# One cast moved to a second copy, and the update's casts interleaved with the update

**Trace summary.** One profiled execution on the slowest core, in us unless ns is written; L12 is line 12 of the kernel. 1 busy time (PEld: TensorE's weight loads), 2 busy tenths in 40 slices (PEclk: granted clock), 3 DMA queues, 4 the chain that ended last, 5 costly groups with the idle time before them and its releaser, 6 DMA issues.

```text
span 1199.7 us, 19441 instructions; the slowest of 8 cores (1189.1 to 1199.7 us)
## 1 busy us (share of the span) xinstructions
PE 918.3 (77%) x7184; PEld 684.9 (57%) x7184; DVE 709.2 (59%) x1054; ACT 488.0 (41%) x947; POOL 22.6 (2%) x68
## 2 busy tenths in 40 slices
PE   0024554398989898989899898989898888989892
PEld 0012222176767676767667676767666666767671
DVE  1335465555757565757666675757676666767444
ACT  1014333144445343445454444444444445454442
POOL 3000000000000000000000000000000000000000
PEclk9995656599999899999999999999999999999996
DMA  7951330300010101010110101010101010100000
GB/s 248 273 180 70 141 105 1 106 1 1 1 71 23 49 10 63 19 53 36 36 44 29 67 5 64 8 70 3 71 1 71 1 71 2 71 1 36 1 36 35
DMA packets 13036, 65.27 MB, mean 54 GB/s; under 512 B 1682, under 2 KB 2706, under 8 KB 6802
## 3 DMA queue, kind: packets, MB, share of 16 engines
q1 hardware_dynamic: 10386, 47.23, 11.9%
q0 software_dynamic: 2560, 16.80, 3.3%
HBM read 47.23 MB, written 16.78 MB: 53 GB/s over the span
## 4 chain that ended last, share of the span: by engine, by line
PE 62%; DVE 16%; ACT 9%; issue 6%; DMA 5%; ACTq 0%; DVEq 0%; SPq 0%; POOL 0%; POOLq 0%
PE pb L660 29%; PE pb L684 14%; PE pb L614 6%; PE pb L619 4%; DVE ofB L399 4%; ACT h3b L711 3%; DMA scanb<-w_ret_t 2%; ACT t4b L732 2%; ACT h2b L691 2%; DMA scanb<-cn_w 2%; PE pb L386 1%; DVE xnb L790 1%; PE pb L705 1%; PE pb L319 1%; PE pb L726 1%
## 5 line engine op out<-in xcount | busy, mean ns | idle before, releaser
L667 ACT ACTIVATE h1b<-pb,svec_s 128x256 bf16<-128x256 f32 x384 | 182.2, 474 | 222.5 <-PE pb L660 222.5
L660 PE MATMUL pb<-xnb,w1b 128*128 128x256 bf16 x2048 | 233.1, 271 | 9.1 <-DVE xnb L790 9.1
L753 DVE TENSOR_SCALAR cplb<-pb,c1col,c0col 128x256 f32<-128x256 f32 x48 | 26.1, 544 | 322.5 <-PE pb L749 322.5
L660 PEld LDWEIGHTS pb<-xnb,w1b 128*128 128x128 bf16 x2048 | 184.3, 97 | 55.3 <-issue 17.2
L684 PE MATMUL pb<-h1b,w2b 128*128 128x256 bf16 x1536 | 181.0, 272 | 0.0
L684 PEld LDWEIGHTS pb<-h1b,w2b 128*128 128x128 bf16 x1536 | 136.8, 97 | 36.5 <-issue 9.8
L614 PE MATMUL pb<-svb,wtsb 128*128 128x256 bf16 x1024 | 149.7, 295 | 7.0 <-issue 6.9
L625 ACT ACTIVATE shalf<-pb,bsum 128x256 f32<-128x256 f32 x128 | 60.7, 475 | 167.6 <-PE pb L619 167.6
L660 PE MATMUL pb<-xnc,w1b 128*128 128x256 bf16 x1024 | 127.1, 288 | 0.2 <-issue 0.2
L691 ACT ACTIVATE h2b<-pb,svec_s 128x256 bf16<-128x256 f32 x192 | 91.1, 475 | 82.1 <-PE pb L684 82.0
L614 PEld LDWEIGHTS pb<-svb,wtsb 128*128 128x128 bf16 x1024 | 105.6, 105 | 31.2 <-issue 12.6
(11 more groups left out here) (129 smaller groups left out, 912.6 us busy)
## 6 DMA issues: line engine op xcount, KB each, us to landing
xs<-x_t SPq DMA_DIRECT2D x24, 1024.0 KB, 6.0
y_t<-xs POOLq DMA_DIRECT2D x16, 1024.0 KB, 4.2
shalf<-x_t SPq DMA_DIRECT2D x4, 1024.0 KB, 12.6
xn<-x_t SPq DMA_DIRECT2D x4, 1024.0 KB, 8.0
of<-cn_w SPq DMA_DIRECT2D x3, 1024.0 KB, 6.6
scanb<-cn_w SPq DMA_DIRECT2D x3, 1024.0 KB, 5.8
of<-w_ret_t SPq DMA_DIRECT2D x2, 1024.0 KB, 12.2
scanb<-w_ret_t SPq DMA_DIRECT2D x2, 1024.0 KB, 14.3
```

The lines of the kernel that those rows point to most:

```text
L660: E("tensor", (lambda k_, m_, cc_, b_, s_: lambda g: g.matmul(out=pb[b_][:, 0:TT], lhsT=w1b[:, cc_, m_ * P:(m_ + 1) * P], rhs=s_[k_ % 2][: ...
L667: E("scalar", (lambda m_, b_: lambda g: g.activation(out=h1b[:, m_, :], in_=pb[b_][:, 0:TT], func=AF.Gelu, bias=svec[:, SV_B1 + m_:SV_B1 + ...
```

**Starting point.**

| what | us |
|---|---|
| time, median of 2 runs | 1226.82 |
| lowest and highest of the two | 1203.92, 1249.73 |
| the profiled execution's own time | 1201.26 |
| its span on the slowest core | 1199.7 |
| TensorE matmuls busy | 918.3 (77%) |
| VectorE busy | 709.2 (59%) |
| ScalarE busy | 488.0 (41%) |
| share of TensorE in the chain that ended last | 62% |
| share of VectorE in it | 16% |

**Computes.**

```python
xn = layernorm(x)
s = scan(xn) @ W.T + b + depthwise_conv5(xn)      # "attention" part
out = xn
for _ in range(3):                                # three cycles
    h = gelu(out @ w1); h = gelu(h @ w2); h = gelu(h @ w3)
    tf = sigmoid(h @ w4)                          # one number per token
    coupling = c0 + c1 * tf                       # c0, c1: from the mean over tokens
    out = out + coupling * twist(out)             # [p_r, -p_i, -o_r, o_i]
y = x + s * silu(out)
```

**Patch.** The three casts of the new state are issued inside `cpl_upd`, each right behind the sum that makes its chunks, and no longer behind all three sums; each waits for its sum. `inb_emit` is no longer called. The first layer of cycle 0 reads `xnb`, so the normalised tile is now cast a second time, to `xnb`, at the end of `pfx_av`, and the signal that the first layer waits for is given behind that second cast.

```diff
@@ pfx_av
             E("vector", (lambda k_: lambda g: g.tensor_copy(
                 out=xnc[k_ % 2][:, :, 2:TT + 2], in_=xn[k_ % 2][:]))(k),
-              inc=("v", 1), tag=f"xncc{k}")
+              tag=f"xncc{k}")
+            E("vector", (lambda k_: lambda g: g.tensor_copy(
+                out=xnb[k_ % 2][:, :, 2:TT + 2], in_=xn[k_ % 2][:]))(k),
+              inc=("v", 1), tag=f"xnbc{k}")
             sig[("xnb", k)] = M("v")
@@ lchain
-                    l1in = xnc if c == 0 else xnb
...
-                        rhs=s_[k_ % 2][:, cc_, 2:TT + 2], start=(cc_ == 0),
-                        stop=(cc_ == NCH - 1)))(k, m, cc, bank, l1in),
+                        rhs=xnb[k_ % 2][:, cc_, 2:TT + 2], start=(cc_ == 0),
+                        stop=(cc_ == NCH - 1)))(k, m, cc, bank),
@@ cpl_upd
             sig[("u1", k, c)] = M("v")
+            if c <= 1:
+                E("vector", (lambda k_, ob_: lambda g: g.tensor_copy(
+                    out=xnb[k_ % 2][:, 0:2, 2:TT + 2], in_=ob_[:, 0:2, :]))(k, ob),
+                  waits=[("t", sig[("l1", k, c, NCH - 1)]),
+                         ("v", sig[("u1", k, c)])], inc=("v", 1),
+                  tag=f"inb{k}_{c + 1}_0")
+                sig[("inbp", k, c + 1, 0)] = ("v", M("v"))
             E("vector", (lambda st_, ob_: lambda g: g.tensor_sub(
                 out=ob_[:, 2:6, :], in0=st_[:, 2:6, :], in1=ob_[:, 2:6, :]))(st, ob),
               inc=("v", 1), tag=f"u2{k}_{c}")
             sig[("u2", k, c)] = M("v")
+            if c <= 1:
+                E("vector", (lambda k_, ob_: lambda g: g.tensor_copy(
+                    out=xnb[k_ % 2][:, 2:6, 2:TT + 2], in_=ob_[:, 2:6, :]))(k, ob),
+                  waits=[("v", sig[("u2", k, c)])], inc=("v", 1),
+                  tag=f"inb{k}_{c + 1}_2")
+                sig[("inbp", k, c + 1, 2)] = ("v", M("v"))
...
             sig[("upd", k, c)] = M("v")
+            if c <= 1:
+                E("vector", (lambda k_, ob_: lambda g: g.tensor_copy(
+                    out=xnb[k_ % 2][:, 6:8, 2:TT + 2], in_=ob_[:, 6:8, :]))(k, ob),
+                  waits=[("v", sig[("upd", k, c)])], inc=("v", 1),
+                  tag=f"inb{k}_{c + 1}_6")
+                sig[("inbp", k, c + 1, 6)] = ("v", M("v"))
@@ the loop over tiles
             cpl_upd(kk, 0)
-            inb_emit(kk, 1)
...
             cpl_upd(kk, 1)
-            inb_emit(kk, 2)
```

More of the change, by code:

```diff
@@ L658, in lchain @@
                         ccw.append(sig[("inbp", k, c, cc)])
-                    l1in = xnc if c == 0 else xnb
-                    E("tensor", (lambda k_, m_, cc_, b_, s_: lambda g: g.matmul(
+                    E("tensor", (lambda k_, m_, cc_, b_: lambda g: g.matmul(
                         out=pb[b_][:, 0:TT], lhsT=w1b[:, cc_, m_ * P:(m_ + 1) * P],
-                        rhs=s_[k_ % 2][:, cc_, 2:TT + 2], start=(cc_ == 0),
-                        stop=(cc_ == NCH - 1)))(k, m, cc, bank, l1in),
+                        rhs=xnb[k_ % 2][:, cc_, 2:TT + 2], start=(cc_ == 0),
+                        stop=(cc_ == NCH - 1)))(k, m, cc, bank),
                       waits=ccw,
```

**Estimate beforehand.** The prediction took TensorE to bound the main phase; 16 x 0.27 = 4.3 us at waiting boundaries and 1.2 us once made about 5.5 us on the undisturbed 1203.92, forecast as 1210 us, range 1197 to 1233.

**After the run.** The kernel now needs 3.1% more time.

The changed kernel took 1242.23 us (median of 11 runs, 1237.65 to 1246.22); the kernel before, run beside it, took 1204.24 us (median of 10). The ratio is 1.031, with a 95% interval of 1.0287 to 1.0333: 38 us slower. (The higher of the two times shown at first, 1249.73 us, was a disturbed run; the ratios use undisturbed runs alone.)

A forecast was written before the change was run, and what follows sets the result against it.

The forecast's parts named there:

- The first two casts come earlier, the third later: New state's casts before the first layer of cycles 1 and 2: two brought forward, the last ending 0.36 us later.
- 0.27 us more at a boundary that waits: Boundary into cycles 1 and 2: first wait gone, yet chunk 6 starts at 755.57 instead of about 755.31.
- 16 such boundaries of 32: TensorE waits for casts at about 16 of 32 boundaries, 9.1 us in all; the others have slack and stay unchanged.
- The second cast of the tile is hidden, but for 1.2 us once: VectorE's 1.22 us cast per tile fits its 4.85 us idle time in 15 of 16 tiles; the first tile's shows.
- The sum, 5.5 us on 1203.92 us: Whole kernel: 4.3 us at waiting boundaries and 1.2 us once; no change by the 2% bound, chance of same 0.87.
- The way to the slower side, 44 us through casts that are not hidden: Inserted casts and second copy wholly unhidden: 32 x 0.75 us and 16 x 1.22 us, about 1247 us; slower 0.09.

**Why the prediction was wrong.**

The forecast was 1210 us, in a range of 1197 to 1233; measured were 1242.2 us against 1204.2.

The main cause of the loss is TensorE's clock: in the changed kernel the granted clock falls behind more of the gaps at the ends of the cycles, where TensorE waits for ScalarE. With these gaps filled by spare matmuls, so that the clock stayed at 1.00 from 300 to 1100 us, the changed kernel took 1207.6 us in place of 1242.2, and was 11.1 us behind the kernel before with the same filling (1196.5 us). About 11 of the 38 us are so the change's own, at a clock that does not fall. On the trace, 37.7 of the 43.2 us between the slowest cores' spans are the same 7184 matmuls taking longer.

- **The first two casts come earlier, the third later.** Right. TensorE stopped waiting for the first cast; the third, which it had never waited for, now held it for 0.53 us in the boundary looked at.
- **0.27 us more at a boundary that waits** (0.26 by its own figures). Right: an undisturbed long cycle went from 21.07 to 21.36 us, 0.29 us.
- **16 such boundaries of 32.** Right for the clock of the kernel before, where slowed matmuls of the convolution part hid the casts at the others (21.82 us before and after). With the clock held up, all 32 waited (64 waits in the kernel before with its gaps filled, 32 without; two to a boundary). So the slack at those boundaries was not slack of the schedule, but time lost to the clock.
- **The second cast of the tile is hidden, but for 1.2 us once.** Nothing against it: put into the kernel before alone it gave a ratio of 1.0018 (0.9987 to 1.0048), no measurable difference. What it does beside the interleaved casts is open (below).
- **The sum, 5.5 us on 1203.92 us.** This step failed. It added waits to a time in which every other duration stays as it is, the granted clock of 0.904 to 0.912 with it, and gave no reason for that; but the clock fell to 0.875 on the slowest core, and the matmuls took longer. TensorE's idle time did grow by 5.5 us, 3.7 us of it in waits for the casts; that it meets the sum to the tenth is chance. Beside it stand 37.7 us more busy time, for which the sum had no term. In the kernel before a tile usually had one slowed cycle; in the changed one, on the slowest cores, two in nearly every tile, the short cycle going from 15.01 to 18.08 us.
- **The way to the slower side, 44 us through casts that are not hidden.** The size came near by luck, the mechanism was another: the second copy was hidden as argued, and the waits for the new state's casts grew by 3.7 us only. No row shown gives the 0.75 us per boundary of that sum.

That the tile's length has the main part in these falls, and not the order of the casts as such, was shown from both sides. The kernel before with nothing but four more matmuls per tile (6.9 us of work in all) took 1234.2 us, and the changed kernel with six fewer (10.4 us of work less) took 1209.0 us, its interleaved order and its waits in place. That the order has no part at all is not shown: with six fewer, the undisturbed cycles of a tile add up to 57.3 us, against 57.2 in the kernel before, yet the granted clocks were 0.896 to 0.903, and 0.904 to 0.912 before.

What a small change of the length does is not in proportion: on the slowest core, tiles of the kernel before most often take 57.9 to 58.3 us, and 14 of 15 tiles of the changed one 61.3 to 61.5. Since the slowest core sets the kernel's time, one core of eight in this pattern is enough: core 0 of the changed kernel took 1207.5 us, core 2 took 1242.9.

Two things stay open. The interleaved casts alone gave 1233.9 us and the second cast alone nothing that can be measured, yet both together gave 1242.2. With both, more tiles of the slowest core had a slowed short cycle (14 of 15, against 8), but no run here shows what decides on that. And why the tile's length has this effect was not taken apart; that some gaps bring a fall and others like them do not was only seen.

The Trainium skill, on the page "TensorE: Matmul & The Clock Gate", section "HAM oscillation — how this bites in real kernels", says that DMA waits which recur in a loop between bursts of matmuls can have the clock throttled anew each time round. The trace agrees in what is seen: the matmuls slowed behind the gaps, round after round, and with the gaps filled the granted clock stood at 1.00. The example of the Trainium skill there has DMA waits of some 3 to 5 us; here the gaps are waits for ScalarE, none longer than 1.0 us, and that they act in the same way is not shown. On the same page of the Trainium skill, section "What's actually happening", stands "For modeling, the ramp penalty is <1% of a typical kernel span"; it speaks there of a kernel's first matmuls. Falls that recur in the steady part cost more here: filled and unfilled, the changed kernel is 34.6 us apart, 2.8% of 1242.2, with the filling's own delay still in it.

**What to carry to other kernels.**

Where the page shows a granted clock below 1 in the steady part, a sum of waits is not yet a forecast: look at which gap of the loop each slowed stretch follows, and give the range room for that pattern to change, in either direction, with any change of the loop's length. To price a change apart from the clock, compare both versions with the gaps filled by spare matmuls. And in a kernel on many cores read all cores: a spread that opens up between cores with equal work was here the first sign of the clock, ahead of any instruction.

**What the runs showed that was not expected.**

Added work of 0.43 us per tile cost about 25 us in 16 tiles, where a plain sum has 7, and 0.65 us per tile left out of the changed kernel gave back 33 us, where a plain sum has 10. Spare matmuls in the gaps, 816 of them (8000 instructions of TensorE against 7184), made the kernel before 1.1% faster (0.9862 to 0.9914), although they lengthened the cycles at full clock by 0.2 to 0.3 us: the slowed stretches that they removed had cost more.
